# Target attention on eight cores: the kept weights go to DRAM in eight copies, and each broadcast reads one copy per sixteen partitions

**Trace summary.** One profiled execution on the slowest core, in us unless ns is written; L12 is line 12 of the kernel. 1 busy time (PEld: TensorE's weight loads), 2 busy tenths in 40 slices (PEclk: granted clock), 3 DMA queues, 4 the chain that ended last, 5 costly groups with the idle time before them and its releaser, 6 DMA issues.

```text
span 191.0 us, 3662 instructions; the slowest of 8 cores (190.1 to 191.4 us)
## 1 busy us (share of the span) xinstructions
PE 179.7 (94%) x1061; PEld 164.8 (86%) x1061; DVE 176.4 (92%) x539; ACT 169.4 (89%) x430; POOL 7.8 (4%) x12
## 2 busy tenths in 40 slices
PE   0999999999999999999999999999999999999960
PEld 0889999979997999989997999889979999798440
DVE  0789999989999999999999999999999999988695
ACT  3069999969998899999999999999999999999585
POOL 2000000000000000000000000000000000000173
PEclk9999999999999999999999999999999999999997
DMA  5969970000359207750689037840860074003830
GB/s 154 223 213 325 329 289 5 0 3 1 64 209 317 105 9 166 290 235 3 98 232 347 21 37 195 286 180 3 119 235 0 3 152 195 0 3 36 216 110 3
DMA packets 8035, 25.84 MB, mean 135 GB/s; under 512 B 1496, under 2 KB 2384, under 8 KB 8016
## 3 DMA queue, kind: packets, MB, share of 16 engines
q1 hardware_dynamic: 8016, 25.62, 45.6%
HBM read 25.46 MB, written 0.16 MB: 134 GB/s over the span
## 4 chain that ended last, share of the span: by engine, by line
PE 89%; POOL 3%; DMA 3%; ACT 1%; DVE 1%; issue 1%; POOLq 1%; SPq 0%; ACTq 0%; DVEq 0%
PE layer_ps L770 47%; PE layer_ps L793 36%; PE score_ps L809 6%; POOL spread L425 3%; DMA keys<-keys_t 3%; ACT hidden L461 1%; DVE spread L660 1%; POOLq L154 0%; PE layer_ps L750 0%; ACT spread L484 0%; DVE kept L634 0%; ACT exps L494 0%; SPq L381 0%; DVE pooled L675 0%; DVE kept L648 0%
## 5 line engine op out<-in xcount | busy, mean ns | idle before, releaser
L770 PE MATMUL layer_ps<-keys,user_weights 128*128 128x200 f32 x512 | 99.6, 339 | 0.6 <-DMA keys<-keys_t 0.4
L461 ACT ACTIVATE hidden<-layer_ps,biases 128x200 f32<-128x200 f32 x254 | 93.6, 521 | 6.3 <-PE layer_ps L770 6.2
L770 PEld LDWEIGHTS layer_ps<-keys,user_weights 128*128 128x128 f32 x512 | 89.6, 193 | 5.8 <-issue 4.4
L593 DVE TENSOR_TENSOR hidden_low<-hidden,hidden_high 128x800 fp32r<-128x800 f32 x62 | 61.2, 987 | 1.4 <-ACT hidden_high L470 1.1
L470 ACT CAST hidden_high<-hidden 128x800 fp32r<-128x800 f32 x61 | 59.3, 973 | 0.6
L558 DVE SCALAR_TENSOR_TENSOR user_weights<-first_sb,key_weights 128x256 f32<-128x256 f32 x128 | 55.8, 478 | 0.0
L793 PE MATMUL layer_ps<-hidden_high,w_high 128*128 128x400 f32 x124 | 51.5, 415 | 0.0
L793 PE MATMUL layer_ps<-hidden_low,w_high 128*128 128x400 f32 x124 | 42.7, 345 | 0.0
L793 PE MATMUL layer_ps<-hidden_high,w_low 128*128 128x400 f32 x124 | 42.7, 344 | 0.0
L476 ACT ACTIVATE hidden<-layer_ps,second_sb 128x400 f32<-128x400 f32 x48 | 35.2, 733 | 1.5 <-PE layer_ps L793 1.5
L660 DVE SCALAR_TENSOR_TENSOR spread<-keys,spread 128x200 f32<-128x200 f32 x98 | 31.7, 361 | 0.0
(11 more groups left out here) (47 smaller groups left out, 63.5 us busy)
## 6 DMA issues: line engine op xcount, KB each, us to landing
keys<-keys_t SPq DMA_DIRECT2D x15, 800.0 KB, 11.6
spread<-kept_dram SPq DMA_DIRECT2D x28, 402.0 KB, 7.9
keys<-keys_t SPq DMA_DIRECT2D x4, 200.0 KB, 5.7
first_sb<-first SPq DMA_DIRECT2D x1, 448.0 KB, 3.9
mask_int<-mask SPq DMA_DIRECT2D x28, 3.1 KB
kept_dram<-kept SPq DMA_DIRECT2D x28, 3.1 KB
second_sb<-second SPq DMA_DIRECT2D x1, 129.5 KB, 5.0
first_sb<-first SPq DMA_DIRECT2D x1, 128.0 KB, 5.2
```

Of the source, the lines that this page charges most:

```text
L461: last = nc.scalar.activation(hidden1[:, b, h, users(s)], layer1_ps[:, ps, h, users(s)], ACT.Relu, bias=biases[:, h, user:user + 1])
L593: nc.vector.tensor_tensor(hidden1_low[:, b], hidden1[:, pair % HIDDEN1_BUFS], hidden1_high[:, b].bitcast(F32), ALU.subtract).then_inc(low1 ...
L770: last = nc.tensor.matmul(layer1_ps[:, ps, h, users(s)], user_weights[:, b, s, h * P:(h + 1) * P], keys[:, pair, users(s)], start=True, st ...
```

**Old kernel.**

| what | before |
|---|---|
| time, median of 3 runs | 194.17 us (193.6 to 194.93) |
| profiled execution, its own time | 193.89 us |
| span of its slowest core | 191.4 us (cores 190.1 to 191.4) |
| TensorE busy | 179.7 us (94%) |
| VectorE busy | 176.4 us (92%) |
| ScalarE busy | 169.4 us (89%) |
| GpSimd busy | 7.8 us (4%) |
| granted clock, cores | 0.990 to 0.996 of full speed |
| DMA | 25.84 MB, 45.6% of 16 engines' span |
| broadcasts `spread<-kept_dram` | 28 of 402.0 KB |
| writes `kept_dram<-kept` | 28 of 3.1 KB |

**Reference program.**

```python
q = query[:, None, :]
qe = jnp.broadcast_to(q, keys.shape)
att_in = jnp.concatenate([qe, keys, qe - keys, qe * keys], axis=-1)   # 4 * 128
h = jax.nn.relu(att_in @ W1 + b1)                                     # 256
h = jax.nn.relu(h @ W2 + b2)                                          # 128
scores = (h @ W3 + b3)[..., 0]
scores = jnp.where(mask_bool, scores, -10000.0)
probs = jax.nn.softmax(scores, axis=-1) * mask_bool
denom = probs.sum(axis=-1, keepdims=True)
probs = jnp.where(denom > 0, probs / jnp.maximum(denom, 1e-12), 0)
return jnp.einsum('bn,bnd->bd', probs, keys)
```

**Patch.**

`kept_dram` gets a leading dimension of eight copies. Each of the four writes of a group carries its rows eight times (the source is read with a broadcast dimension), and each broadcast transfer takes copy c for the sixteen partitions 16c to 16c + 15. The number of transfers, their order and their semaphores stay.

```diff
+COPIES = 8
...
-        kept_dram = nc.dram_tensor("kept_dram", (N_PAIRS, ROW), F32, kind="Internal").ap()
+        kept_dram = nc.dram_tensor("kept_dram", (COPIES, N_PAIRS, ROW), F32, kind="Internal").ap()
...
                 for q in range(QUADRANTS):
-                    sp.dma_start(rows_of(kept_dram, g, q),
-                                 kept[QUADRANT * q:QUADRANT * q + GROUPS[g] // QUADRANTS, g % 2]
-                                 ).then_inc(kept_written, 16)
+                    rows = kept[QUADRANT * q:QUADRANT * q + GROUPS[g] // QUADRANTS, g % 2]
+                    copied = kept_dram[:, GROUP_START[g]:GROUP_START[g] + GROUPS[g]].rearrange(
+                        "c (r q) n -> q r c n", q=QUADRANTS)[q]
+                    sp.dma_start(copied, rows.rearrange("r (o n) -> r o n", o=1).to_broadcast(
+                        [GROUPS[g] // QUADRANTS, COPIES, ROW])).then_inc(kept_written, 16)
...
-                    row = kept_dram[first_pair:first_pair + n].rearrange("(o a) n -> o (a n)", o=1)
-                    sp.dma_start(spread[:, s, part * n * ROW:(part + 1) * n * ROW], row.to_broadcast([P, n * ROW])
+                    rows = kept_dram[:, first_pair:first_pair + n].rearrange("c (o a) n -> c o (a n)", o=1)
+                    sp.dma_start(spread[:, s, part * n * ROW:(part + 1) * n * ROW],
+                                 rows.to_broadcast([COPIES, P // COPIES, n * ROW])
                                  ).then_inc(spread_loaded[s][part], 16)
```

**Predicted.** The prediction took the loop to be bound by compute on TensorE, with the changed stage a detour nobody waits for. A faster broadcast and a later write each counted 0 us: 194.17 + 0, predicted 194.2 us, range 193.0 to 196.0.

**After the run.** Change in run time: +8.8%.

The changed kernel takes 211.31 us (median of 4 runs, 209.85 to 212.49) against 194.20 us before (4 runs): 1.0883 times as long, 95% interval 1.0843 to 1.0922. The spans of the cores in the profiled execution run from 198.1 to 208.2 us, where they were 190.1 to 191.4. Some executions ran in a slower state of the chip: the ratios leave them out, the medians do not.

The account below looks back on a forecast made before the run.

Parts of the forecast that it names:

- The loop is bound by compute, and nobody waits for the broadcast, so a faster one gives nothing: Main loop: 89% of the chain of waits is TensorE, 3% DMA; VectorE's pooling waits only for TensorE; gain 0 us.
- The larger write lands up to 1 us later: Each group's write to DRAM, now 16 rows instead of 2: up to 1 us later, absorbed by slack, cost 0 us.
- the slack of 1.4 us: Between first part's landing and VectorE's first use: 7.03 - 5.6 us, if that part lands like the fastest one.
- The bytes into SBUF stay, and the landing may become shorter: Broadcasts into SBUF: same bytes, read from eight DRAM places; landing, median 7.8 us, least 5.6, may shorten, giving 0 us.
- The order of SyncE's queue stays: SyncE's DMA queue: the change leaves the order of its transfers as it was; no separate time given.
- The strongest way to slower: Write and broadcast together 2.4 us later: VectorE stalls about 1 us in six groups, 200 us; slower by over 1%: 0.16.

**Why the prediction was wrong.**

The main cause of the measured 1.088: the new outer dimension of eight keeps each broadcast on 8 of the 16 DMA engines. With that pattern alone, reading a single copy, the kernel took 204.9 us, 10.5 of the 17.1 us lost; with the eight copies written and read as in the change and only the outer dimension turned from 8 to 16, it fell from 211.3 to 198.0 us. The other cause is the write, whose eight copies go through two engines: alone it took 198.3 us, +3.9. When both shapes were widened (16 engines for the broadcast, 4 for the write) and all eight copies still written and read, the kernel took 194.7 us, 1.0033 times the time before (0.9997 to 1.0069).

- *The loop is bound by compute, and nobody waits for the broadcast, so a faster one gives nothing.* The reading was right: before, TensorE was 89% of the chain of waits, and VectorE waited for no broadcast. That a faster broadcast would give nothing was not put to the test, as reading from eight places did not make it faster: with 16 engines the pieces took no less time (210 to 226 ns on the eight cores against 146 to 182 with one copy read), and the kernel took 198.0 us against 198.3.
- *The larger write lands up to 1 us later, and the slack of 1.4 us takes it up.* This is the step that failed first; the slack is the time by which the first part of a group landed before VectorE's first use of it. From the first write's issue to the first broadcast it took 4.85 us instead of 2.08 in the first group, +2.8 us, twice the slack. No row stood behind the 1 us. All the pieces of a group's four writes go through two engines (a DMA share of 0.12), 32 on each instead of 4; with 16 on each of four engines, in two transfers instead of four, it took 3.7 to 3.9 us.
- *The slack of 1.4 us, if the first part lands like the fastest one.* A middling figure, not one that every core has. VectorE would have come to its first use 9.2 us after the write's issue, as before, and waits for what comes later than that. But when the first part lands differs from core to core: with the write of eight copies alone, the first group's write phase was 2.5 to 3.0 us longer on every core, and VectorE then waited anything from 0 to 2.5 us.
- *The bytes into SBUF stay, and the landing may become shorter.* Wrong, and the costliest step. The bytes stay, the engines do not: the DMA share fell to about 0.53 with 148 to 159 GB/s in stretches where only broadcasts ran, against 1.00 and 304 GB/s before, and 1.01 and 271 GB/s once the outer dimension was 16.
- *The order of SyncE's queue stays.* True of the issue, not of the work on each engine. Four broadcasts and half of the keys behind them kept the eight engines busy into the next group, and the next write had to wait its turn. With the eight-engine pattern alone, its small write took up to 6.5 us in the second to fifth groups; with all keys asked for at the start, so that none stood behind the broadcasts, it took 2.1 to 2.8 us from the second group on, and the kernel 1.0276 times the time before instead of 1.054. The same early keys without the pattern left the time as it was (1.0006).
- *The strongest way to slower: the pattern is spread worse over the DMA engines, 1 us of wait in each of six groups, 200 us.* This was the mechanism, though slower in all had been given only 0.16, and its price was too low. The waits were 2.5 to 4.3 us each, 18.8 us in all on the slowest core, and VectorE, at 92% busy before, could make up almost none: its span grew by 16.8 us.

How wide a transfer runs could have been read from the change: the Trainium skill, on "DMA: Bandwidth & Descriptors", section "Rules for kernel authors", says that "an outermost dim of size c < 16" such as a leading broadcast of c copies "confines the whole DMA to at most c engines". The trace agrees: 8 end marks fewer for each of the 28 broadcasts.

Of the 10.5 us of the broadcast's pattern, asking for the keys early returned 4.4 (204.9 to 200.4 us). On that run's slowest core the rest stands in two places: a wait of 3.6 us in the first group, whose write the early keys delayed, and the last group's broadcasts, which took 14.5 us on eight engines where the same early keys without the pattern left them 7.9; they stand near the end of its chain of waits.

Two things stay open. The two causes alone sum to 14.5 us, together they cost 17.1. That both draw on one slack would give such an excess; TensorE's granted clock, which fell to half for two stretches of 3.3 us on the slowest core, may have a part in it; no run separates them. And the loss is uneven. In each of the changed kernel's four executions one of two neighbouring cores (0 and 1, 2 and 3, 4 and 5, 6 and 7) ended 5.5 to 10.1 us after the other, now the one and now the other; before, in the profiled execution, they ended at most 1.0 us apart. With the write of eight copies alone the earlier core of each two ended at 189.6 to 191.6 us, hardly later than before, and the later one at 195.0 to 196.9. As the metric is the slowest core, this is a large part of the measured loss, and no run shows what makes the difference.

**What to carry to other kernels.**

Before changing a DMA's access pattern, look at the outermost dimension of both sides: one of eight took this broadcast from sixteen engines to eight, and turning the two broadcast dimensions round gave them back. A detour through DRAM has a deadline; write it down as one sum (here 9.2 us for write and first landing) and hold each new cost against what is left of it. And a transfer that keeps a few engines longer can also delay a small one that is issued after it (here up to 6.5 us instead of about 2.1), so look at the next stage's writes as well.

**What the runs showed of the hardware.**

- Pieces of the write of eight copies took 87 to 107 ns each on two engines (64 of them per group), and 121 to 124 ns on four, where they took 69 to 82 ns with one copy. Halving the number per engine and of transfers shortened the write phase by only 1.1 us (4.85 to 3.74).
- With the broadcast's pattern alone, the first part took 5.2 to 5.5 us to its use after its issue on core 0 where VectorE waited for it, and 5.9 to 8.3 us on core 1, in one execution. The cores of such a run ended at 194.1 to 203.0 us, and here too one of two neighbours ended 4.1 to 5.7 us after the other. What sets the slower cores apart was not tried.
- Issuing a broadcast with the two-dimensional source took SyncE 600 ns (median) instead of 430.
- On the slowest core of the changed kernel TensorE was busy for only 4.47 of the 6.8 us from 54.8 to 61.6 us, around VectorE's first wait; from 61.7 to 65.0 us its granted clock was 0.50, the lower of its two levels (1.2 instead of 2.4 GHz). The same came again from 85.6 to 88.9 us, behind the second wait. Before, the slowest core had the full clock from 12.5 to 189.5 us. What this cost was not separated.
